# A fused GroupNorm attention and linear attention kernel: orders and shares of the elementwise work redrawn, four sets of statistics for five

## The chip, the cores and the metric

The kernel runs on one core of a Trainium2 chip. The metric is the device time of one execution in microseconds (us). A core has five engines with a queue each: TensorE (PE; its weight loads are shown apart as PEld), VectorE (DVE), ScalarE (ACT), GpSimd (POOL) and SyncE (SP, here only DMA issues). Each engine works through its queue in the order in which it is written; engines wait for one another by semaphores.

## The reference

Two blocks on eight images of 16 x 16 positions and 128 channels, float32. A group has 4 channels, a head of the second block 16.

```python
# block 1: GroupNorm, attention over the 256 positions, residual
h = group_norm(x, gn_scale, gn_bias)          # 32 groups, eps 1e-5
q, k, v = h @ wq + bq, h @ wk + bk, h @ wv + bv
attn = softmax(q @ k^T * C**-0.5, axis=-1)
x1 = (attn @ v) @ wo + bo + x
# block 2: linear attention with 8 heads of 16, residual
q, k, v = split(x1 @ w_qkv + b_qkv)
q = softmax(q, axis=-1)                       # over the 16 of a head
k = softmax(k, axis=-2)                       # over the 256 positions
out = (k^T v applied to q, head by head) @ w_out + b_out
y = x1 + out * sigmoid(gamma) + beta
```

## The kernel before

Everything lies on the chip at once: 128 channels on the partitions, and image b (0 to 7) as 256 columns. The host gives x already transposed. For every image the same chain runs; the images follow one another through it, offset in time.

Block 1 for an image b: `channel_stats` (VectorE) takes the statistics of the channels. The images are grouped into sets (`STAT_SETS`); for a set, `spread_stats` (VectorE) lays the statistics out by a mask, `gather` (TensorE) sums them over each group, `group_stats` and `add_eps` (VectorE) give mean and variance, `set_rstd` (GpSimd) the reciprocal root. `h_norm` (VectorE) writes hT. The product of q and k weights is folded into one matrix a, so that scores are hT^T (a hT): `u_product` makes a hT, `s_product` the scores. Images other than 0 do this in two-part float32r: a tensor t is split into t_hi (a cast: `h_high`, `u_high`, `x1T_high`) and t_lo = t - t_hi (`h_low`, `u_low`, `x1T_low`), and a product is the sum of three. Then `s_max` (VectorE), `s_exp` (ScalarE, with the sums), `s_recip` (VectorE), `normal_probs` (the product of probabilities and reciprocals), `p_transposes` (TensorE), `pT_copy` (ScalarE), `att_product` (TensorE) with the values from `val_product` and `val_copy`, and `x1_sum` (VectorE), which writes x1T.

Block 2, images 0 to 5 in pairs, 6 and 7 alone: `q_product` and `kT_product` in two-part form from x1T_hi and x1T_lo; q is biased (`q_bias`), turned (`q_turn`), and goes through the softmax of its heads: `q_maxima`, `q_shift`, `q_exp`, `q_sums`, `q_recip`, `q_normal`, `q_turn_back`. k goes through `k_max`, `k_exp_t`, `k_transposes`, `k_copy`; `v_product`, `v_copy`; `ctx_product`, `ctx_mask`, `m_product`, `m_copy`, `y_product`. At the end `y_sum` adds sigmoid(gamma) times the product to y_all, into which `x1_plus_bias` has put x1T plus the output's bias, and SyncE stores the image.

The order on each engine is written out by hand as a list of calls at the end of each engine's function, with `wait_ge` on the semaphores between. Several kinds of step can run on either of two engines and exist twice (`h_low`, `x1T_low`, `normal_probs`, `q_normal`, `x1_plus_bias` on VectorE and GpSimd; `val_copy`, `h_high`, `x1T_high`, `q_bias` on VectorE and ScalarE). Before, VectorE has for instance `h_low` of images 2 and 7, `h_high` of 4 and 6, `x1T_low` of 0 to 4 and `normal_probs` of 3; no step of GpSimd reads a PSUM bank; what reads one is VectorE's or ScalarE's. Bank numbers (`U_PS` and so on) say in which of the eight PSUM banks a product goes.

Of the kernel before, what the change touches and what calls it, by code (L numbers as in the profile page):

```python
# [5 lines left out]
F32 = mybir.dt.float32  # L6
F32R = mybir.dt.float32r
ALU = mybir.AluOpType
# [13 lines left out]
def build(nc, xT, w_qk, w_vo, w_one, yT):  # L22
# [9 lines left out]
    STAT_SETS = [(0, 1), (1, 2), (2, 4), (4, 6), (6, 8)]  # L32
# [3 lines left out]
    with ExitStack() as ctx:  # L36
# [12 lines left out]
        neg_half = sb("neg_half", [P, J])  # L49
# [23 lines left out]
        rstd = sb("rstd", [P, B])  # L73
# [28 lines left out]
        A_PS = 2  # L102
        AB_PS = 4
        WVO_PS = 2
        VB_PS = 0
        YB_PS = 0
        GR_PS = 1
        GATHER_PS = [0, 3, 5, 7, 1]
        U_PS = [6, 1, 7, 4, 6, 3, 7, 1]
        S_PS = [3, 7, 2, 0, 4, 6, 2, 1]  # L110
        VAL_PS = [6, 6, 5, 4, 2, 5, 2, 7]
        ATT_PS = [1, 2, 3, 3, 4, 3, 2, 6]
        KT_PS = [0, 0, 7, 0, 4, 0, 2, 1]
        QT_PS = [5, 0, 4, 0, 6, 0, 0, 6]
        V_PS = [5, 0, 0, 0, 3, 0, 7, 0]
        KTR_PS = [6, 0, 5, 0, 5, 0, 7, 5]
        CTX_PS = [3, 1, 4, 0, 6, 1, 5, 4]
        M_PS = [3, 1, 5, 2, 3, 4, 7, 1]
        Y_PS = [7, 3, 4, 3, 6, 0, 5, 2]
        REST_PS = 5  # L120
# [37 lines left out]
        half_ready, eps_ready, ident_ready, groups_ready, heads_ready, sig_plus = (sem(n) for n in ("half_ready", "eps_ready", "ident_ready", "groups_ready", "heads_ready", "sig_plus"))  # L158
        rstd_ready, a_lo_ready, w1_lo_ready, h_lo_ready_pool, pn_ready_pool, qsh_ready = (sem(n) for n in ("rstd_ready", "a_lo_ready", "w1_lo_ready", "h_lo_ready_pool", "pn_ready_pool", "qsh_ready"))
        x1T_lo_ready_pool, x1b_ready_pool, q_ready_pool, sig_exp, a_ready, a_hi_ready = (sem(n) for n in ("x1T_lo_ready_pool", "x1b_ready_pool", "q_ready_pool", "sig_exp", "a_ready", "a_hi_ready"))  # L160
        u_ready, wvo_plain_ready, w1_hi_ready, wvo_ready, h_hi_ready_act, probs_ready = (sem(n) for n in ("u_ready", "wvo_plain_ready", "w1_hi_ready", "wvo_ready", "h_hi_ready_act", "probs_ready"))
        u_hi_ready, val_ready_act, pT_ready, x1T_hi_ready_act, qb_ready_act, kexp_ready = (sem(n) for n in ("u_hi_ready", "val_ready_act", "pT_ready", "x1T_hi_ready_act", "qb_ready_act", "kexp_ready"))
        v_ready, k_ready, qexp_ready, m_ready, place_ready, stats_ready = (sem(n) for n in ("v_ready", "k_ready", "qexp_ready", "m_ready", "place_ready", "stats_ready"))
        bq_ready, spread_ready, sig_ready, mv_ready, a_scaled_ready, h_ready = (sem(n) for n in ("bq_ready", "spread_ready", "sig_ready", "mv_ready", "a_scaled_ready", "h_ready"))
        a_bias_ready, veps_ready, smax_ready, h_lo_ready_dve, val_ready_dve, s_inv_ready = (sem(n) for n in ("a_bias_ready", "veps_ready", "smax_ready", "h_lo_ready_dve", "val_ready_dve", "s_inv_ready"))
        u_lo_ready, h_hi_ready_dve, v_bias_ready, x1T_ready, x1T_lo_ready_dve, pn_ready_dve = (sem(n) for n in ("u_lo_ready", "h_hi_ready_dve", "v_bias_ready", "x1T_ready", "x1T_lo_ready_dve", "pn_ready_dve"))
        x1T_hi_ready_dve, qb_ready_dve, qt_ready, qmax_ready, kmax_ready, kinv_ready = (sem(n) for n in ("x1T_hi_ready_dve", "qb_ready_dve", "qt_ready", "qmax_ready", "kmax_ready", "kinv_ready"))
        y_bias0_ready, y_bias_ready, ctx_ready, x1b_ready_dve, qsum_ready, qinv_ready = (sem(n) for n in ("y_bias0_ready", "y_bias_ready", "ctx_ready", "x1b_ready_dve", "qsum_ready", "qinv_ready"))
        qT_ready, y_ready, q_ready_dve, eps_done, gr_done, a_done = (sem(n) for n in ("qT_ready", "y_ready", "q_ready_dve", "eps_done", "gr_done", "a_done"))
        gather_done, a_bias_done, u_done, wvo_done, s_done, v_bias_done = (sem(n) for n in ("gather_done", "a_bias_done", "u_done", "wvo_done", "s_done", "v_bias_done"))  # L170
        val_done, pT_done, att_done, qT_done, kT_done, v_done = (sem(n) for n in ("val_done", "pT_done", "att_done", "qT_done", "kT_done", "v_done"))
        ktr_done, y_bias_done, ctx_done, m_done, y_done = (sem(n) for n in ("ktr_done", "y_bias_done", "ctx_done", "m_done", "y_done"))
# [5 lines left out]
        def _(sp):  # L178
# [22 lines left out]
            sp.wait_ge(y_ready, 1)  # L201
            store(0)
            sp.wait_ge(y_ready, 2)
            store(1)
            sp.wait_ge(y_ready, 3)
            store(2)
            sp.wait_ge(y_ready, 4)
            store(4)
            sp.wait_ge(y_ready, 5)
            store(3)  # L210
            sp.wait_ge(y_ready, 6)
            store(5)
            sp.wait_ge(y_ready, 7)
            store(6)
            sp.wait_ge(y_ready, 8)
            store(7)
# [3 lines left out]
        def _(pool):  # L220
# [11 lines left out]
            def make_half():  # L232
                pool.memset(neg_half[:, :], -0.5).then_inc(half_ready, 1)

            def make_eps():
                pool.memset(eps_rows[:, :], 0.0).then_inc(pool_set, 1)
                pool.wait_ge(pool_set, 1)
                pool.memset(eps_rows[:, 0:P - P % 3].rearrange("p (h k) -> p h k", k=3)[:, :, 2], EPS * (L // 2) / GC).then_inc(eps_ready, 1)

# [14 lines left out]

            def sigmoid_plus():
                pool.tensor_tensor(sig_d[:, :], sig_e[:, :], one[:, :], ALU.add).then_inc(sig_plus, 1)

# [3 lines left out]

            def a_low():
                pool.tensor_tensor(a_lo[:, :], a_full[:, :], a_hi[:, :].bitcast(F32), ALU.subtract).then_inc(a_lo_ready, 1)

            def w1_low():
                pool.tensor_tensor(w1_lo[:, :], w1_qk, w1_hi[:, :].bitcast(F32), ALU.subtract).then_inc(w1_lo_ready, 1)
# [5 lines left out]
            def normal_probs(b):  # L272
                pool.tensor_tensor(probs[:, b, :, :], probs[:, b, :, :], s_inv[:, b, :].unsqueeze(2).to_broadcast([P, J, L]),  # L273
                                   ALU.mult).then_inc(pn_ready_pool, 1)

            def q_shift(b, n=1):
                pool.tensor_tensor(grouped(several(q, b, n)), grouped(several(q, b, n)), over_heads(several(q_max, b, n)),  # L277
                                   ALU.subtract).then_inc(qsh_ready, 1)
# [4 lines left out]

            def x1_plus_bias(b):
                pool.tensor_tensor(y_all[:, b, :], x1T[:, b, :], y_bias[:, :].to_broadcast([P, L]), ALU.add).then_inc(x1b_ready_pool, 1)

            def q_normal(b, n=1):
                pool.tensor_tensor(grouped(several(q, b, n)), grouped(several(q, b, n)), over_heads(several(q_inv, b, n)),  # L288
                                   ALU.mult).then_inc(q_ready_pool, 1)

            make_half()
            make_eps()
# [3 lines left out]
            make_heads()  # L296
            pool.wait_ge(sig_exp, 1)
# [29 lines left out]
            pool.wait_ge(s_inv_ready, 5)
# [965 lines left out]
```

## Time and profile before

| what | us |
|---|---|
| median of three runs | 59.2 |
| lowest and highest of them | 59.1, 59.27 |
| the profiled execution, its own time | 59.3 |
| its span, first to last instruction | 57.3 |
| busy time of PE, PEld, DVE, ACT, POOL | 51.4, 46.2, 51.3, 38.4, 33.0 |

The profile is of one execution. Its span is 2.0 us shorter than its own time. Busy time is the time in which an engine had an instruction in work; matmuls overlap and their ends are modelled. The records of neighbouring instructions of one engine overlap by a little, so that a step in a row of steps takes somewhat less than its record. The chain of waits is the work that ended last, followed back from the last instruction to what released each.

### The profile page before, as it was taken

Reading aid. Unit: us, or ns where it says so; the run is one execution under the profiler, and the core shown is the slowest. Engines: PE = TensorE matmul, PEld = TensorE weight load, DVE = VectorE, ACT = ScalarE, POOL = GpSimd, SP = SyncE. Lnnn points to the kernel's source line nnn. Section 1 sums busy time; section 2 is a strip of 40 time slices with the busy share of each in tenths; the row PEclk is TensorE's granted clock in tenths of the full one; section 3 lists DMA queues with packets and bytes.
Section 4 is the critical chain, followed back from the end, with each engine's and each line's share of the span. In section 5 each row is a group of like instructions: output and inputs, shape, how many; then the busy total and the mean of one; then the engine's idle time right before and its main releaser. Section 6 shows DMA issues by size and latency. Waiting matters only on the chain.

```text
span 57.3 us, 1062 instructions
## 1 busy us (share of the span) xinstructions
PE 51.4 (90%) x345; PEld 46.2 (81%) x345; DVE 51.3 (90%) x145; ACT 38.4 (67%) x113; POOL 33.0 (58%) x54
## 2 busy tenths in 40 slices
PE   4979399999999999999999999599999999999900
PEld 4969159969999989896788999489999999999600
DVE  2455999999999999999999999999999999999940
ACT  1811217787799999784629999964995597766100
POOL 5791518999875950473009897997779053364000
PEclk9999999999999999999999999999999999999999
DMA  0679840000000000000000000000000502000273
GB/s 0 175 246 286 234 162 0 0 0 0 6 11 0 0 0 6 0 0 0 0 0 0 0 0 0 0 11 0 0 0 0 183 0 92 0 0 0 92 251 115
DMA packets 2740, 2.68 MB, mean 47 GB/s; under 512 B 304, under 2 KB 2608, under 8 KB 2736
## 3 DMA queue, kind: packets, MB, share of 16 engines
q1 hardware_dynamic: 2592, 2.49, 13.5%
q10 hardware_dynamic: 144, 0.14, 0.8%
q8 instruction: 2, 0.03, 0.3%
q14 instruction: 2, 0.02, 0.1%
HBM read 1.58 MB, written 1.05 MB: 46 GB/s over the span
## 4 chain that ended last, share of the span: by engine, by line
DVE 58%; PE 28%; DMA 6%; SPq 1%; issue 1%
DVE neg_smax L629 8%; DVE hT L618 6%; DMA xT_all<-in_x 6%; DVE x1T_lo L657 5%; PE bank L1075 5%; DVE uT_lo L642 5%; PE bank L1062 5%; DVE x1T L653 4%; PE bank L1083 4%; DVE stats L591 4%; PE bank L1080 3%; DVE y_all L706 3%; PE bank L1049 3%; DVE q_max L674 2%; DVE vals L636 2%; DVE q L671 2%
## 5 line engine op out<-in xcount | busy, mean ns | idle before, releaser
L273 POOL TENSOR_TENSOR probs<-probs,s_inv 128x512 f32<-128x512 f32 x7 | 7.5, 1077 | 7.7 <-DVE s_inv L639 7.5
L396 ACT ACTIVATE probs<-bank,neg_smax 128x256 f32<-128x256 f32 x16 | 7.4, 472 | 1.1 <-DVE neg_smax L629 1.0
L1049 PE MATMUL bank<-probsT,vals 128*128 128x256 f32 x32 | 8.1, 379 | 0.0
L407 ACT ACTIVATE probsT<-bank 128x512 f32<-128x512 f32 x8 | 4.8, 602 | 2.0 <-PE bank L1043 2.0
L1049 PEld LDWEIGHTS bank<-probsT,vals 128*128 128x128 f32 x32 | 5.6, 190 | 0.6
L277 POOL TENSOR_TENSOR q<-q,q_max 128x512 f32<-128x512 f32 (+1 forms) x5 | 4.5, 893 | 2.5 <-DVE q_max L674 2.4
L629 DVE TENSOR_REDUCE neg_smax<-bank 128x2 f32<-128x512 f32 x8 | 5.4, 676 | 0.0
L260 POOL TENSOR_TENSOR rstd<-mv,neg_half 128x2 f32<-128x2 f32 (+1 forms) x5 | 3.2, 649 | 3.3 <-DVE mv L610 1.8
L1043 PE MATMUL bank<-ident,probs 128*128 128x128 f32 x32 | 4.8, 272 | 0.0
L1037 PE MATMUL bank<-wvo,hT 128*128 128x128 f32 x32 | 4.7, 278 | 0.1
L591 DVE BATCH_NORM_STATS2 stats<-xT_all 128x6 f32<-128x256 f32 x8 | 3.2, 411 | 1.6 <-DMA xT_all<-in_x 1.6
L269 POOL TENSOR_TENSOR hT_lo<-hT,hT_hi 128x256 fp32r<-128x256 f32 x5 | 4.1, 831 | 0.8 <-DVE hT_hi L647 0.8
L990 PE MATMUL bank<-x1T_hi,w_hi 128*128 128x512 f32 (+1 forms) x10 | 3.9, 394 | 0.6 <-DVE x1T_lo L657 0.6
L990 PE MATMUL bank<-hT_hi,uT_hi 128*128 128x256 f32 x14 | 4.4, 314 | 0.0
L288 POOL TENSOR_TENSOR q<-q,q_inv 128x512 f32<-128x512 f32 (+1 forms) x4 | 3.4, 842 | 1.8 <-DVE q_inv L700 1.8
L1037 PEld LDWEIGHTS bank<-wvo,hT 128*128 128x128 f32 x32 | 4.1, 191 | 0.3 <-DVE hT L618 0.3
L1075 PE MATMUL bank<-k_exp,v 128*128 128x128 f32 x32 | 4.3, 278 | 0.0
L417 ACT ACTIVATE kT_exp<-bank,neg_kmax 128x256 f32<-128x256 f32 x8 | 3.8, 479 | 0.8 <-DVE neg_kmax L677 0.7
L1062 PEld LDWEIGHTS bank<-one_s,x1T 128*128 128x128 f32 x32 | 4.1, 191 | 0.2
L1062 PE MATMUL bank<-one_s,x1T 128*128 128x128 f32 x32 | 4.2, 275 | 0.0
L1083 PE MATMUL bank<-qT,m_s 128*128 128x256 f32 x16 | 4.2, 384 | 0.0
L1043 PEld LDWEIGHTS bank<-ident,probs 128*128 128x128 f32 x32 | 3.8, 140 | 0.3
(123 smaller groups left out, 166.3 us busy)
## 6 DMA issues: line engine op xcount, KB each, us to landing
xT_all<-in_x SPq DMA_DIRECT2D x8, 128.0 KB, 3.2
out_y<-y_all SPq DMA_DIRECT2D x8, 128.0 KB, 1.8
one_s<-in_w_one SPq DMA_DIRECT2D x1, 256.0 KB, 3.5
qk_s<-in_w_qk ACTq DMA_DIRECT2D x1, 134.0 KB, 2.8
vo_s<-in_w_vo SPq DMA_DIRECT2D x1, 128.0 KB, 3.3
```

What stands on the lines that cost most here:

```text
L273: pool.tensor_tensor(probs[:, b, :, :], probs[:, b, :, :], s_inv[:, b, :].unsqueeze(2).to_broadcast([P, J, L]), ALU.mult).then_inc(pn_read ...
L396: e = act.activation(probs[:, b, j, :], full(S_PS[b])[:, j, :], ACT.Exp, bias=neg_smax[:, b, j:j + 1], accum_out=s_sum[:, b, j:j + 1])
L407: act.activation(probsT[:, b, :, :], full(S_PS[b]), ACT.Copy).then_inc(pT_ready, 1)
L591: dve.bn_stats(stats[:, b, :], xT_all[:, b, :]).then_inc(stats_ready, 1)
L629: dve.tensor_reduce(neg_smax[:, b, :], full(S_PS[b]), AX_X, ALU.max, negate=True).then_inc(smax_ready, 1)
L990: pe.matmul(out_ps, w_hi, m_hi, start=True, stop=False)
L1037: m = pe.matmul(pairs(VAL_PS[b])[:, j, :], hT[:, b, j * P:(j + 1) * P], wvo[:, :], start=True, stop=True)
L1043: t = pe.transpose(full(S_PS[b])[:, k, j * P:(j + 1) * P], probs[:, b, j, k * P:(k + 1) * P], ident[:, :])
L1049: m = pe.matmul(wide(ATT_PS[b]), vals[:, b, k, :], probsT[:, b, k, :], start=(k == 0), stop=(k == J - 1))
L1062: m = pe.matmul(blocks(V_PS[b], n)[:, i, :], several(x1T, b, n)[:, i * P:(i + 1) * P], w1_v, start=True, stop=True)
L1075: m = pe.matmul(square(CTX_PS[b]), v1[:, b, j * C:(j + 1) * C], k_exp[:, b, j * C:(j + 1) * C], start=(j == 0), stop=(j == J - 1))
L1083: pe.matmul(wide(Y_PS[b]), m_s[:, b, :], qT[:, b, :], start=True, stop=True).then_inc(y_done, 1)
```

## The change

The computation stays the same; what changes is which engine does a step and in which order each queue stands.

- Statistics: the sets are images 0; 1 and 2; 3 and 4; 5 to 7 (before: 0; 1; 2 and 3; 4 and 5; 6 and 7). Each set has a spread, a gather, an added eps and a reciprocal root of its own.
- VectorE to ScalarE: `val_copy` of 0, 2 and 3 (1 comes to VectorE), `h_high` of 4 and 6, `q_bias` of 0 and 1, `x1T_high` of 3 and 5 (4 comes to VectorE).
- VectorE to GpSimd: `x1T_low` of 0 and 1, `normal_probs` of 3, `q_normal` of 4 and 5, `x1_plus_bias` of 6, `scale_bq`. The `h_low` of VectorE are now those of 3 and 5.
- ScalarE to VectorE: the cast `w1_high`, `m_copy` of 0. GpSimd to VectorE: `q_shift` of 4 and 5.
- On every engine the order is another, the banks too; TensorE has lost its one filler matmul after the start; the last image stored is 6.

```diff
-    STAT_SETS = [(0, 1), (1, 2), (2, 4), (4, 6), (6, 8)]
+    STAT_SETS = [(0, 1), (1, 3), (3, 5), (5, 8)]
...
+            def scale_bq():
+                pool.wait_ge(spread_set, 1)
+                pool.tensor_scalar(spread[:, BQ_SET, 0:1], vec(BQ), SCALE, None, ALU.mult).then_inc(bq_ready, 1)
...
             pool.wait_ge(sig_exp, 1)
             sigmoid_plus()
-            pool.wait_ge(mv_ready, 2)
-            set_rstd(0)
             pool.wait_ge(a_hi_ready, 1)
             a_low()
+            pool.wait_ge(mv_ready, 1)
+            set_rstd(0)
             pool.wait_ge(veps_ready, 1)
...
+            def w1_high():
+                dve.tensor_copy(w1_hi[:, :], w1_qk).then_inc(w1_hi_ready, 1)
...
+            def m_copy(b):
+                dve.tensor_scalar(m_s[:, b, :], square(M_PS[b]), k_inv[:, b:b + 1], None, ALU.mult).then_inc(m_ready_dve, 1)
...
+            def q_shift(b, n=1):
+                dve.tensor_tensor(grouped(several(q, b, n)), grouped(several(q, b, n)), over_heads(several(q_max, b, n)),
+                                   ALU.subtract).then_inc(qsh_ready_dve, 1)
```

VectorE at the start, from the sigmoid to hT of image 0, before (mv is the aggregation of `group_stats`, spread the layout of `spread_stats`):

```order
L604 RECIPROCAL sig<-sig_d 128x1
L591 BN_STATS stats<-xT_all 128x6
L610 BN_AGGR mv<-bank3 128x2
L614 SCALAR_TENSOR_TENSOR a_full<-bank1,qk_s,a_plain 128x128
L610 BN_AGGR mv<-bank0 128x2
L591 BN_STATS stats<-xT_all 128x6 x2
L599 TENSOR_TENSOR spread<-stats,place 128x48
L618 TENSOR_SCALAR hT<-xT_all,mv,rstd 128x256
```

and after:

```order
L614 RECIPROCAL sig<-sig_d 128x1
L617 SCALAR_TENSOR_TENSOR a_full<-bank2,qk_s,a_plain 128x128
L604 BN_STATS stats<-xT_all 128x6
L624 BN_AGGR mv<-bank0 128x2
L604 BN_STATS stats<-xT_all 128x6
L609 TENSOR_TENSOR spread<-stats,place 128x48
L604 BN_STATS stats<-xT_all 128x6
L628 TENSOR_SCALAR a_bias<-bank3,qk_s 128x1
L609 TENSOR_TENSOR spread<-stats,place 128x48
L631 TENSOR_SCALAR hT<-xT_all,mv,rstd 128x256
```

a_full now stands ahead of the statistics of image 2, one aggregation is gone from in front of hT, and a_bias and a second spread have come there.

GpSimd in the first half, from the low part of the a matrix on, before (hT_lo is `h_low`, probs `normal_probs`):

```order
L263 TENSOR_TENSOR a_lo<-a_full,a_hi 128x128
L260 TENSOR_TENSOR rstd<-mv,neg_half 128x2
L260 TENSOR_TENSOR rstd<-mv,neg_half 128x1
L266 TENSOR_TENSOR w1_lo<-one_s,w1_hi 128x256
L260 TENSOR_TENSOR rstd<-mv,neg_half 128x2
L269 TENSOR_TENSOR hT_lo<-hT,hT_hi 128x256 x2
L273 TENSOR_TENSOR probs<-probs,s_inv 128x512
L269 TENSOR_TENSOR hT_lo<-hT,hT_hi 128x256 x2
```

and after:

```order
L263 TENSOR_TENSOR a_lo<-a_full,a_hi 128x128
L267 TENSOR_TENSOR rstd<-mv,neg_half 128x1
L267 TENSOR_TENSOR rstd<-mv,neg_half 128x2 x2
L270 TENSOR_TENSOR hT_lo<-hT,hT_hi 128x256 x2
L274 TENSOR_TENSOR probs<-probs,s_inv 128x512
L278 TENSOR_TENSOR w1_lo<-one_s,w1_hi 128x256
L270 TENSOR_TENSOR hT_lo<-hT,hT_hi 128x256
L267 TENSOR_TENSOR rstd<-mv,neg_half 128x3
```

a_lo now stands ahead of the first rstd, and w1_lo behind the first probs product, with two hT_lo ahead of both.

VectorE where block 2 has begun, around the x1T_lo of image 4, before:

```order
L665 CAST x1T_hi<-x1T 128x256
L681 RECIPROCAL k_inv<-k_sum 128x2
L653 SCALAR_TENSOR_TENSOR x1T<-bank4,v_bias,xT_all 128x256
L684 SCALAR_TENSOR_TENSOR y_bias0<-bank0,qk_s,sig 128x1
L688 TENSOR_TENSOR y_bias<-y_bias0,qk_s 128x1
L691 TENSOR_TENSOR ctxT<-bank3,same_head 128x128
L694 TENSOR_SCALAR y_all<-x1T,y_bias 128x256
L657 TENSOR_TENSOR x1T_lo<-x1T,x1T_hi 128x256
```

and after:

```order
L639 TENSOR_REDUCE neg_smax<-bank1 128x2
L684 RECIPROCAL k_inv<-k_sum 128x2
L693 TENSOR_TENSOR ctxT<-bank6,same_head 128x128
L687 TENSOR_REDUCE q_sum<-q 128x32
L670 TENSOR_TENSOR x1T_lo<-x1T,x1T_hi 128x256
L690 RECIPROCAL q_inv<-q_sum 128x32
L699 TENSOR_SCALAR m_s<-bank3,k_inv 128x128
```

The cast to x1T_hi and the y_all sum no longer stand close ahead of that x1T_lo; q_inv of images 2 and 3, for which GpSimd's next step then waits, stands behind it.

## Rows read from the trace of the kernel before

**Rows 1.** Chain that ended last: start us, us, engine, tile and line.

```profile
36.26 0.76 DVE x1T_lo L657
...
37.16 0.47 PE bank L990
...
44.95 0.22 PE bank L1080 x2
...
53.22 1.78 DVE y_all L706 x4
```

**Rows 2.** Busy time by stretch: stretch, its length, engines (instructions), granted clock, DMA.

```profile
core 0: us, PE busy (x) PEld busy (x) DVE busy (x) ACT busy (x) POOL busy (x), PEclk, DMA share, GB/s
7.00:10.50 3.50, 3.34 (x18) 2.65 (x19) 3.50 (x17) 1.86 (x6) 2.06 (x4) 1.00 0.22 79
10.50:37.10 26.60, 25.89 (x183) 23.16 (x181) 26.53 (x69) 22.45 (x70) 17.67 (x21) 1.00 0.01 1
37.10:53.20 16.10, 16.04 (x117) 15.33 (x118) 15.46 (x42) 11.79 (x35) 9.27 (x13) 1.00 0.08 25
```

**Rows 3.** Timeline of VectorE and GpSimd: start us, us, engine, line, operation.

```profile
11.51 0.41 DVE L632 TENSOR_TENSOR hT_lo<-hT,hT_hi 128x256 fp32r<-128x256 f32 x1
...
17.81 2.21 POOL L273 TENSOR_TENSOR probs<-probs,s_inv 128x512 f32<-128x512 f32 x2 [0.92 <-DVE s_inv L639]
...
19.41 0.89 DVE L632 TENSOR_TENSOR hT_lo<-hT,hT_hi 128x256 fp32r<-128x256 f32 x1
20.22 0.28 DVE L647 CAST hT_hi<-hT 128x256 fp32r<-128x256 f32 x1
...
48.08 0.34 DVE L694 TENSOR_SCALAR y_all<-x1T,y_bias 128x256 f32<-128x256 f32 x1
```

**Rows 4.** The line that writes hT: shortest, median, longest duration in ns.

```profile
L618 DVE TENSOR_SCALAR hT<-xT_all,mv,rstd x8: 397/408/822, 6.9 to 17.6; 128x256 f32<-128x256 f32 x8
```

**Rows 5.** Groups by line, VectorE, shapes apart: count, busy us, mean ns, idle before.

```profile
L618 DVE TENSOR_SCALAR hT<-xT_all,mv,rstd 128x256 f32<-128x256 f32 x8 | 4.0, 524 | 0.0
...
L657 DVE TENSOR_TENSOR x1T_lo<-x1T,x1T_hi 128x256 fp32r<-128x256 f32 x5 | 3.2, 659 | 0.0
...
L632 DVE TENSOR_TENSOR hT_lo<-hT,hT_hi 128x256 fp32r<-128x256 f32 x2 | 1.3, 652 | 0.0
L665 DVE CAST x1T_hi<-x1T 128x256 fp32r<-128x256 f32 x3 | 1.3, 429 | 0.0
...
L694 DVE TENSOR_SCALAR y_all<-x1T,y_bias 128x256 f32<-128x256 f32 x2 | 1.1, 530 | 0.0
...
L647 DVE CAST hT_hi<-hT 128x256 fp32r<-128x256 f32 x2 | 0.9, 456 | 0.0
```

**Rows 6.** Groups by line, shapes apart: steps that move, on VectorE and ScalarE.

```profile
L636 DVE COPY vals<-bank 128x256 f32<-128x256 f32 x4 | 1.6, 394 | 0.0
...
L661 DVE TENSOR_TENSOR probs<-probs,s_inv 128x512 f32<-128x512 f32 x1 | 0.7, 680 | 0.0
...
L410 ACT ACTIVATE x1T_hi<-x1T 128x256 fp32r<-128x256 f32 x5 | 2.1, 419 | 0.0
...
L413 ACT ACTIVATE qc<-bank,qk_s 128x512 f32<-128x512 f32 x2 | 1.4, 690 | 0.6 <-PE bank L992 0.5
```

**Rows 7.** Chain that ended last, VectorE's steps at the start.

```profile
5.73 0.17 DVE mv L610
5.90 0.20 DVE a_full L614
...
6.88 0.11 DVE spread L599
...
7.48 0.13 DVE a_bias L622
```

**Rows 8.** Timeline around hT of image 0, three engines.

```profile
6.88 0.46 POOL L263 TENSOR_TENSOR a_lo<-a_full,a_hi 128x128 fp32r<-128x128 f32 x1
6.95 0.54 DVE L618 TENSOR_SCALAR hT<-xT_all,mv,rstd 128x256 f32<-128x256 f32 x1
7.54 0.70 PE L1013 MATMUL bank<-hT,a_full 128*128 128x256 f32 x2
```

More of the change, by code:

```diff
@@ L654, in x1_sum, with x1T_high @@
                                          op0=ALU.add, op1=ALU.add).then_inc(x1T_ready, 1)
+            def x1T_high(b):
+                dve.tensor_copy(x1T_hi[:, b, :], x1T[:, b, :]).then_inc(x1T_hi_ready_dve, 1)
             def x1T_low(b):
@@ new lines, in _ @@
+            k_max(2, 2)
+            dve.wait_ge(ctx_done, 1)
+            ctx_mask(1)
+            dve.wait_ge(q_ready, 1)
+            q_turn_back(0, 2)
+            dve.wait_ge(s_done, 8)
+            s_max(7)
+            dve.wait_ge(kexp_ready, 2)
+            k_recip(2, 2)
+            dve.wait_ge(ctx_done, 2)
+            ctx_mask(0)
+            dve.wait_ge(qexp_ready, 2)
+            q_sums(2, 2)
+            x1T_low(4)
+            dve.wait_ge(qsum_ready, 2)
+            q_recip(2, 2)
@@ L1050, in att_product, with kT_product @@
                 m.then_inc(att_done, 1)
+            def kT_product(b, n=1):
+                split_product(wide(KT_PS[b], n), w1_hi[:, C:2 * C], w1_lo[:, C:2 * C], several(x1T_hi, b, n),
+                              several(x1T_lo, b, n)).then_inc(kT_done, 1)
             def q_product(b, n=1):
@@ L1054, in q_product, with k_transposes @@
                               several(x1T_lo, b, n)).then_inc(qT_done, 1)
-            def kT_product(b, n=1):
-                split_product(wide(KT_PS[b], n), w1_hi[:, C:2 * C], w1_lo[:, C:2 * C], several(x1T_hi, b, n),
-                              several(x1T_lo, b, n)).then_inc(kT_done, 1)
+            def k_transposes(b, n=1):
+                for i in range(n * J):
+                    t = pe.transpose(blocks(KTR_PS[b], n)[:, i, :], several(kT_exp, b, n)[:, i * P:(i + 1) * P], ident[:, :])
+                t.then_inc(ktr_done, 1)
             def v_product(b, n=1):
@@ L1063, in v_product @@
                 m.then_inc(v_done, 1)
-            def k_transposes(b, n=1):
-                for i in range(n * J):
-                    t = pe.transpose(blocks(KTR_PS[b], n)[:, i, :], several(kT_exp, b, n)[:, i * P:(i + 1) * P], ident[:, :])
-                t.then_inc(ktr_done, 1)
-            def y_bias_product():
-                pe.matmul(square(YB_PS), wout, vec_from(BV1), start=True, stop=True).then_inc(y_bias_done, 1)
             def ctx_product(b):
@@ L1100, in _ @@
             u_product(0)
-            pe.wait_ge(spread_ready, 4)
-            gather(3)
             pe.wait_ge(vo_in, 16)
```

999 lines of the change are left out of this document (481 added, 518 removed).

## The prediction, written before the change was run

> **What bounds the kernel now.** I read the chain of waits first. From the arrival of the third image to 36.26 us it is VectorE work almost throughout; its last VectorE piece there is the x1T_lo at 36.26, and from 37.16 on it is TensorE work up to the four final y_all sums at 53.22 [rows 1]. So VectorE seems to bound the first two thirds and TensorE the last one. The busy times of three stretches correct that: TensorE is busy 3.34 of 3.50 us (7.0 to 10.5), 25.89 of 26.60 (10.5 to 37.1) and 16.04 of 16.10 (37.1 to 53.2), at a granted clock of 1.00 in all three [rows 2]. TensorE therefore stands still for only 0.16 + 0.71 + 0.06 = 0.93 us after 7.0 us. The chain names VectorE because VectorE has no idle time either, but what VectorE gives up comes back only as far as TensorE can use it. This caps the change.
>
> Where VectorE loses time shows when equal shapes are kept apart. A step with two SBUF inputs, or with one input and its output both in SBUF, has two durations. hT_lo takes 0.41 us at 11.51 and 0.89 at 19.41; a cast takes 0.28 at 20.22; y_all <- x1T takes 0.34 at 48.08 [rows 3]; the median hT is 408 ns and the longest 822 [rows 4]. The long hT_lo of 19.41 lies on two GpSimd products that run from 17.81 to 20.02, and ends 0.28 us after them [rows 3]. So the loser waits to the end of the other's whole instruction, and a lost race costs up to the length of that.
>
> The sum of this loss, count times (mean less undisturbed): hT 8 x (524 - 408) = 0.93; x1T_lo 5 x (659 - 410) = 1.25; hT_lo 2 x (652 - 410) = 0.48; the casts 3 x (429 - 280) + 2 x (456 - 280) = 0.80; y_all <- x1T 2 x (530 - 340) = 0.38 us. Together 3.8 us [rows 3 to 5].
>
> **The change, part by part.**
>
> *Work leaves VectorE.* Two vals copies (2 x 0.39), the one probs product (0.68), two x1T_lo (2 x 0.41), three casts less the one for w1_hi (2 x 0.28), the q bias of images 0 and 1 (0.69 by ScalarE's form of it), one y_all <- x1T (0.34): 3.9 us; one q product leaves and one q subtraction of the same shape comes. m_s of image 0 comes, about 0.28. Net some 3.6 us of records; neighbours overlap by about 0.08, so near 3 us [rows 3, 5, 6]. ScalarE and GpSimd take that over.
>
> *The locked steps.* VectorE has 18 steps of the lockable large kinds instead of 24. In the order of the three excerpts they stand where GpSimd's next step waits for something VectorE has yet to produce: hT_lo(3), hT(4) and the w1_hi cast come before or just behind the s_inv that releases GpSimd's first probs product; x1T_lo(4) stands ahead of the q_inv for which GpSimd waits. I followed both queues with the durations of before and find about 1.5 us of lock left of 3.8 (mainly hT_lo(3) behind GpSimd's hT_lo(2), 0.4, and x1T_lo(2) between two probs products, 0.4); an estimate, bounded by 0 and 3.8. It matters only where TensorE waits for the step, and by that reckoning VectorE has idle time from about 19 us on.
>
> *The wait at 37 us.* TensorE's only large wait ends with x1T_lo(4): its products begin at 37.16 [rows 1]. That step stood behind a locked cast and a locked y_all sum and was locked itself. In the new order the cast is earlier, the y_all sum later, and GpSimd rests. The wait goes; with the smaller ones at most 0.93 us come back [rows 2].
>
> *The start.* Both orders begin with the statistics of image 2, whose data land at 5.3 us. Until hT(0) VectorE loses one aggregation (0.17) and a_full (0.20, now earlier) and gains a_bias (0.13) and a spread product (0.11): 0.13 us less, by the steps of the chain [rows 7]. hT(0) took 0.54 us beside a_lo, which GpSimd began at 6.88; a_lo now precedes rstd(0), so hT(0) takes 0.41: 0.13 less [rows 4, 8]. The uT product of image 0 thus starts 0.26 us before 7.54 [rows 8], and what hangs on it as much earlier. If a_lo now holds up rstd(0), whose operation it precedes, this gain is lost: a_full needs nothing of image 2, so I take a_lo to be done by then. Bounds: -0.26 to +0.1.
>
> *One gather fewer.* Four sets need four gathers; TensorE ran a pair of 128x128 records like it in 0.22 us at 44.95 [rows 1]. Between hT(0) and the first values that pair was on its path: -0.22. The dropped filler matmul stood in idle time and counts nothing.
>
> *New waits.* An order as densely packed as this one left 0.06 us idle in 16.1 (37.1 to 53.2) [rows 2]; over the 43 us after 10.5 that is about 0.2. The tightest places I found are the kT product of images 4 and 5 behind x1T_lo(4), the uT product of image 4 behind GpSimd's hT_lo(4), and the last context products behind ScalarE's k_exp copies, with under 0.2 us in hand each. Bounds: 0 to 0.9, as each of these could cost a half of a large step.
>
> *How much room TensorE has, by another count.* In 10.5 to 37.1 the matmul rows leave 0.71 us, the rows of weight loads 26.60 - 23.16 = 3.44 us [rows 2]. The Trainium skill, Perfetto Trace Analysis, Identifying the Most-Contended Engine, calls matmul busy time a poor measure of headroom and asks for that of weight loads; by it up to 3.44 us could come back there. I keep 0.71: in this stretch one load of 128 columns often serves a matmul of 256 or 512, so that the share of the loads says little there.
>
> Sum: -0.26 - 0.22 - 0.93 + 0.2 = -1.2 us. The profiled execution took 59.3 us, its span 57.3 and 2.0 around it, which the change leaves; it lies 0.1 above the median 59.2 of three runs. 59.2 - 1.2 = **58.0 us**, 2% faster. All edits of stores, banks and semaphores have one answer, nothing: the last y_all sums and their stores keep their count and order of engines.
>
> **The rivals.**
>
> *A, ScalarE becomes the bound; slower.* ScalarE is busy 22.45 of 26.60 us in 10.5 to 37.1, idle 4.15 [rows 2]. In that stretch it gains two vals copies (0.39 each, as on VectorE), an hT_hi and an x1T_hi (0.42 each) and a q bias (0.69): 2.3 us of records, some 2.0 net [rows 6]. With the stretch shorter by 0.9 us its idle time falls to about 1.2. Its queue is strict: uT_hi(7), for instance, stands ahead of the v1 copies and k_exp of images 2 and 3 and waits for a product that TensorE issues late. If its waits still need the 4.15 us of before, everything behind is 2.9 us late: 58.0 + 2.9 = 60.9. It decides against the change once ScalarE's waits exceed 1.2 + 1.2 = 2.4 us. Against it: most of its waits of before were for VectorE, which now runs ahead.
>
> *B, the locks move instead of going.* GpSimd gets more work (a probs product, two x1T_lo, a y_all sum). If as much is lost as before, VectorE is still relieved by 3 us, but TensorE waits as before, and only the start without its lock share and the gather remain: -0.13 - 0.22, 58.8 us. Against it: 18 steps instead of 24 and the positions above.
>
> *C, TensorE has the room that the weight loads show.* If its first stretch can be filled like 37.1 to 53.2, where the loads are busy 15.33 of 16.10 (95%) [rows 2], that stretch shrinks to 23.16 / 0.95 = 24.3 us, 2.3 instead of 0.71 less: 58.0 - 1.6 = 56.4 us. This is the result of the rule above. Against it: the matmul rows there follow each other with hardly a gap.
>
> **How the numbers follow.** Forecast 58.0 with its own bounds, 57.4 (no new waits, and gaps under the modelled matmul ends worth 0.4) to 58.6: 0.64. A: 0.12, of which some 0.03 ends within 0.3% of 59.2 and 0.08 above it. B: 0.17, of which 0.02 within 0.3%. C: 0.07. A difference of 0.3% (0.18 us) is about what a measurement of this kernel can tell from none. Faster 0.87, same 0.05, slower 0.08. The range takes in B and leaves out C and most of A: 57.3 to 59.0.
>
> **What would show it.** Right: the uT product of image 0 starts near 7.3 us; TensorE's idle time after 7 us falls below 0.4; the means of hT, x1T_lo, hT_lo and the casts on VectorE fall towards 0.41, 0.41, 0.41 and 0.28; VectorE has idle time of 2 us or more before 37 us, with no product of TensorE waiting for x1T_lo. Wrong: TensorE waits that end with ScalarE's probsT, kT_exp or uT_hi (A); two-valued durations as before (B); TensorE finishing its products earlier than 52 us (C). The sum fails if a_lo now delays rstd(0), or if a single wait over 0.5 us appears that I have not named.

## The result, and the profile after

The changed kernel takes 56.7 us (median of 4 runs, 56.58 to 56.75) against 59.23 us (4 runs, 59.1 to 59.27): a ratio of 0.957, 95% interval 0.955 to 0.959, so 2.5 us or 4.3% less. The forecast was 58.0 us with a range of 57.3 to 59.0: the direction was right, the size was not, and the time lies below the range. It is near the 56.4 us of rival C, which had been given 0.07. Each time of an experiment below is the median of that kernel's undisturbed executions and each ratio is to the kernel before, run again beside it (medians of 59.24 to 59.45 us); only the profiled execution of the first experiment was a disturbed one (59.53 us, granted clock 0.97).

The head of the page after: span, busy time of each engine (share, instructions), and the shares of the chain of waits.

```profile
span 55.0 us, 1049 instructions
...
PE 50.0 (91%) x342; PEld 45.9 (84%) x342; DVE 45.8 (83%) x134; ACT 38.9 (71%) x117; POOL 35.3 (64%) x58
...
PE 79%; DMA 7%; SPq 6%; DVE 2%; issue 1%
```

VectorE, which read 51.3 us of busy time (90% of the span of 57.3) before, is down to 45.8. The chain of before went through VectorE for 58% of the span; now 79% of it is TensorE. In order of time it is TensorE without a gap from 8.39 to 51.84 us (start, us, what; the middle left out):

```profile
4.54 3.81 DMA vo_s<-in_w_vo
8.39 0.49 PE bank L1010 x2
8.88 0.97 PE bank L1016 x4
9.85 1.34 PE bank L1024 x12
```

The busy times by stretch, which answer to [rows 2]; the two stretches of 24.80 and 15.60 us hold 186 and 117 of TensorE's records, and those of 26.60 and 16.10 before held 183 and 117:

```profile
10.50:35.30 24.80, 24.80 (x186) 23.43 (x185) 21.56 (x61) 22.04 (x69) 17.31 (x20) 1.00 0.01 2
35.30:50.90 15.60, 15.60 (x117) 14.76 (x115) 15.42 (x44) 12.20 (x37) 11.48 (x16) 1.00 0.10 34
```

For the account I take a stretch with equal work at both ends: from the scores of image 0 to the last product for y, 315 matmul records in each kernel. First before, then after (the same columns):

```profile
8.90:54.50 45.60, 44.81 (x315) 40.75 (x313) 44.87 (x120) 35.64 (x107) 28.54 (x35) 1.00 0.04 13
```

```profile
8.72:52.27 43.55, 43.54 (x315) 40.54 (x313) 39.66 (x110) 36.20 (x111) 30.21 (x38) 1.00 0.05 16
```

This stretch gives 45.60 - 43.55 = 2.05 us. The matmul rows of before leave 45.60 - 44.81 = 0.79 us idle, yet 2.05 came back: 1.26 us of standing still lay under rows that read as busy. The weight loads add up to the same in both, 40.75 and 40.54 us.

Where that time was shows in another view of the same trace, the waits of the weight loads (PEld: what waited, for whom; us in total, times, longest). Before, from 8.7 us on:

```profile
PEld bank L990 <- issue: 0.8, 1, 0.8
PEld bank L990 <- DVE uT_lo L642: 0.5, 1, 0.5
PEld bank L990 <- DVE hT_lo L632: 0.4, 2, 0.2
PEld bank L1037 <- DVE hT L618: 0.3, 1, 0.3
PEld bank L990 <- DVE x1T_lo L657: 0.3, 1, 0.3
```

and the matmuls of the same stretch:

```profile
PE bank L990 <- DVE x1T_lo L657: 0.6, 1, 0.6
```

The loads waited 2.3 us in six places (the 0.8 is the wait at 37 us, which the matmul view gives as 0.6), five of them for a step of VectorE, and by the matmul view the sixth, too. After, a single one of 0.2 us or more is left, at 51.1 us, and it is for no engine:

```profile
PEld bank L1074 <- issue: 0.3, 1, 0.3
```

One of the places, before, shows how a matmul row covers it (timeline; the hT_lo that is waited for is the long one of 19.41 [rows 3]):

```profile
19.75 0.60 PE L1043 MATMUL bank<-ident,probs 128*128 128x128 f32 x4
...
20.35 0.19 PEld L990 LDWEIGHTS bank<-hT_hi,a_hi 128*128 128x128 f32 x1 [0.24 <-DVE hT_lo L632]
20.35 0.38 PE L990 MATMUL bank<-hT_hi,a_hi 128*128 128x256 f32 x1
```

and the same four transposes and their successor after, where nothing waits:

```profile
17.89 0.60 PE L1034 MATMUL bank<-ident,probs 128*128 128x128 f32 x4
18.25 0.37 PE L981 MATMUL bank<-hT_hi,a_hi 128*128 128x256 f32 x1
```

The four transposes read 0.60 us both times. After, the next matmul starts 0.36 us behind their start; before, 0.60. The row reaches 0.24 us past the moment at which the next product can begin, and a wait of that length vanishes under it. The Trainium skill (Perfetto Trace Analysis, Identifying the Most-Contended Engine) says that matmul busy time is not a good measure of how close a kernel is to its limit, and asks, among other things, for the busy share of the weight loads. On the first this trace agrees: 0.79 us idle where 2.05 came back. The share alone would have promised too much: the loads leave 45.60 - 40.75 = 4.85 us before and still 3.01 after. Their waits, 2.3 us before and 0.3 after, come near what came back.

A step of VectorE is called locked here when it stands still beside a step of GpSimd, as in the prediction. The lockable shapes after (by line, shapes apart: count, busy us, mean ns, idle before), which answer to [rows 5]:

```profile
L631 DVE TENSOR_SCALAR hT<-xT_all,mv,rstd 128x256 f32<-128x256 f32 x8 | 3.0, 404 | 0.0
...
L670 DVE TENSOR_TENSOR x1T_lo<-x1T,x1T_hi 128x256 fp32r<-128x256 f32 x3 | 1.5, 493 | 0.0
...
L645 DVE TENSOR_TENSOR hT_lo<-hT,hT_hi 128x256 fp32r<-128x256 f32 x2 | 0.9, 436 | 0.0
...
L667 DVE CAST x1T_hi<-x1T 128x256 fp32r<-128x256 f32 x2 | 0.6, 292 | 0.0
L709 DVE TENSOR_SCALAR y_all<-x1T,y_bias 128x256 f32<-128x256 f32 x1 | 0.6, 554 | 0.0
```

Before, the means were 524, 659, 652, 429 and 530 ns [rows 5]; all but the last fell. By the undisturbed durations of the prediction, what is left is 3 x (493 - 410) + 2 x (436 - 410) + (554 - 340) = 0.5 us of 3.8, and 0.5 us more in a step that had not been locked before (the y_bias sum, below).

### The profile page after: what moved, and what is told of

Read it like the earlier page. It is cut to its first block, busy times and chain, and to the rows that moved or that the text cites. A ratio compares the mean times of both kernels' runs of the same rounds, so it can differ in the third digit from the quotient of the medians.

```text
span 55.0 us, 1049 instructions
## 1 busy us (share of the span) xinstructions
PE 50.0 (91%) x342; PEld 45.9 (84%) x342; DVE 45.8 (83%) x134; ACT 38.9 (71%) x117; POOL 35.3 (64%) x58
## 4 chain that ended last, share of the span: by engine, by line
PE 79%; DMA 7%; SPq 6%; DVE 2%; issue 1%
PE bank L1040 13%; PE bank L981 8%; PE bank L982 8%; PE bank L983 8%; DMA vo_s<-in_w_vo 7%; PE bank L1063 7%; PE bank L1024 6%; PE bank L1058 6%; PE bank L1034 6%; SPq L180 6%; PE bank L1074 6%; PE bank L1068 3%; PE bank L1053 3%; PE bank L1016 2%; DVE y_all L716 2%; PE bank L1010 1%
## 5 line engine op out<-in xcount | busy, mean ns | idle before, releaser
L274 POOL TENSOR_TENSOR probs<-probs,s_inv 128x512 f32<-128x512 f32 x8 | 8.7, 1090 | 2.9 <-DVE s_inv L649 2.9
L289 POOL TENSOR_TENSOR q<-q,q_inv 128x512 f32<-128x512 f32 (+1 forms) x5 | 4.4, 886 | 4.0 <-DVE q_inv L690 4.0
L285 POOL TENSOR_TENSOR q<-q,q_max 128x512 f32<-128x512 f32 (+1 forms) x4 | 3.4, 843 | 2.6 <-DVE q_max L681 2.6
L1063 PE MATMUL bank<-k_exp,v 128*128 128x128 f32 x32 | 4.8, 279 | 0.0
L663 DVE SCALAR_TENSOR_TENSOR x1T<-bank,v_bias,xT_all 128x256 f32<-128x256 f32 x8 | 3.8, 478 | 1.0 <-PE bank L1040 1.0
L293 POOL TENSOR_TENSOR y_all<-x1T,y_bias 128x256 f32<-128x256 f32 x7 | 4.7, 685 | 0.0
L281 POOL TENSOR_TENSOR x1T_lo<-x1T,x1T_hi 128x256 fp32r<-128x256 f32 x5 | 3.7, 730 | 1.1 <-ACT x1T_hi L419 1.1
L1063 PEld LDWEIGHTS bank<-k_exp,v 128*128 128x128 f32 x32 | 4.2, 191 | 0.1
L422 ACT ACTIVATE qc<-bank,qk_s 128x512 f32<-128x512 f32 (+1 forms) x5 | 3.1, 614 | 1.6 <-PE bank L983 1.6
L716 DVE SCALAR_TENSOR_TENSOR y_all<-bank,sig,y_all 128x256 f32<-128x256 f32 x8 | 3.8, 480 | 0.5 <-PE bank L1074 0.4
```

Source lines behind the costliest of these rows:

```text
L716: dve.scalar_tensor_tensor(out=y_all[:, b, :], in0=wide(Y_PS[b]), scalar=sig[:, :], in1=y_all[:, b, :], op0=ALU.mult, op1=ALU.add).then_in ...
L1063: m = pe.matmul(square(CTX_PS[b]), v1[:, b, j * C:(j + 1) * C], k_exp[:, b, j * C:(j + 1) * C], start=(j == 0), stop=(j == J - 1))
```

## The experiments

Two theories stood against each other. **L**: VectorE stood still beside GpSimd's steps, TensorE waited for VectorE, and the change took that away. **M**: what counts is the work that left VectorE. A further question, **H** against **R**, was whether TensorE's rows of before hid room (H) or could be taken as they read (R). Of longer edits the code shows a part.

**Locks out of the kernel before, first try.** Order and split stay; GpSimd's tile-wide products are left out, and powers of a few columns stand in their places (`same_time(2)` is one of 128x2):

```
-                pool.tensor_tensor(hT_lo[:, b, :], hT[:, b, :], hT_hi[:, b, :].bitcast(F32),
-                                   ALU.subtract).then_inc(h_lo_ready_pool, 1)
+                same_time(2).then_inc(h_lo_ready_pool, 1)
...
+            pool.memset(x1T_lo[:, 5:8, :].bitcast(F32), 0.0).then_inc(zero_pool, 1)
```

> The kernel before, in its own order and with its own split of the work, but GpSimd's products over whole SBUF tiles (h_lo, x1T_lo, w1_lo, probs, q shift, q product, y_all) are replaced by powers of 2 to 4 columns that take GpSimd about as long; those products are left out, and their tiles hold zeros or the value before the step. Theory L (VectorE stood still beside GpSimd's tile-wide steps, and TensorE waited for VectorE): VectorE's hT falls from 524 to about 400 ns and x1T_lo from 659 to about 410, TensorE's stretch from the scores of image 0 to the last y product falls from 45.6 to 44.0 to 44.6 us, and the time from 59.2 to 57.2 to 58.2 us. Theory M (the some 3.6 steps that left VectorE are what counted): the means fall as well, but the time stays at 58.8 us or above.

Measured: 58.05 us, ratio 0.979 (0.975 to 0.983). The means fell as expected (x1T_lo 418 ns), but hT did not, and its first instance says why (timeline):

```profile
7.23 0.46 POOL L271 TENSOR_TENSOR a_lo<-a_full,a_hi 128x128 fp32r<-128x128 f32 x1
7.30 1.46 DVE L631 TENSOR_SCALAR hT<-xT_all,mv,rstd 128x256 f32<-128x256 f32 x1
...
7.62 0.74 POOL L311 MEMSET x1T_lo<- 128x768 f32 x1
8.30 0.31 POOL L312 MEMSET w_lo<- 128x256 f32 x1
```

hT of image 0 took 1.46 us beside the fills that I had added on GpSimd: here a fill, which reads nothing, locked too, and three GpSimd steps in a row kept VectorE out until the last of them ended (8.61). The 58.05 us lie in the range of L and not in that of M, but with this start the kernel says little on the size.

**The same without the fills.** The products that are left out are read as constants:

```
-                    m = split_product(wide(U_PS[b], n), a_hi[:, :], a_lo[:, :], several(hT_hi, b, n), several(hT_lo, b, n))
+                    m = split_product(wide(U_PS[b], n), a_hi[:, :], a_lo[:, :], several(hT_hi, b, n),
+                                      several(hT_lo, b, n) if b in (2, 7) else zeros[:, 0:n * L])
```

> As the first kernel without GpSimd's tile-wide products (the kernel before, order and split as they were, the same products left out and replaced by powers of 2 to 4 columns), but without the fills by GpSimd and ScalarE that held back its start: the products that are left out are read as constant zeros, or as x1T in the sum of y. In the first one a fill of 128x768 on GpSimd lay beside hT of image 0, which took 1.46 us, and the first scores came at 10.63 us instead of 8.90. Theory L (the standing still of VectorE is nearly all of what the change gained): with the start back at 8.8 to 8.9 us, 56.5 to 57.3 us. If the standing still is only the half that the first one showed (58.05 us, its start set aside), 57.7 to 58.2 us, and the moved work or the order has the rest.

Measured: 57.02 us, ratio 0.960 (0.956 to 0.963): L. GpSimd is about as busy as before (32.4 against 33.0 us). The lockable steps, and the product that came at 37.16 before [rows 1]:

```profile
L620 DVE TENSOR_SCALAR hT<-xT_all,mv,rstd 128x256 f32<-128x256 f32 x8 | 3.1, 406 | 0.2 <-POOL rstd L267 0.2
...
L659 DVE TENSOR_TENSOR x1T_lo<-x1T,x1T_hi 128x256 fp32r<-128x256 f32 x5 | 2.1, 419 | 0.1
...
L667 DVE CAST x1T_hi<-x1T 128x256 fp32r<-128x256 f32 x3 | 0.9, 287 | 0.0
```

```profile
9.11 1.10 PE L1030 MATMUL bank<-hT,uT 128*128 128x256 f32 x4
...
35.11 0.47 PE L994 MATMUL bank<-x1T_hi,w_hi 128*128 128x512 f32 x1
...
50.43 1.95 PE L1088 MATMUL bank<-qT,m_s 128*128 128x256 f32 x8
```

The scores of image 0 come 0.21 us later than before (two fills on VectorE stand ahead of the statistics); from there to the last products 9.11 to 50.43 = 41.32 us against 8.90 to 52.53 = 43.63 before. That is 2.3 us with the old order, the old split and all 24 large steps still on VectorE. Matched matmul by matmul, the time is gained in a few places: 0.5 us up to the val product behind hT at 12.71, 0.25 behind hT_lo at 20.35, 0.45 around x1T_lo and uT_lo at 26.5 to 27.8, 0.8 at 37.16, and 0.3 spread over the rest. They are the places of the weight loads' waits.

**Moved work alone.** The kernel before with four PSUM-reading steps moved to ScalarE (what leaves VectorE):

```
-            dve.wait_ge(val_done, 3)
-            val_copy(0)
...
-            val_copy(3)
...
-            val_copy(2)
...
-            q_bias(0, 2)
```

> The kernel before with four steps that read PSUM (the val copies of images 0, 3 and 2 and the q bias of images 0 and 1) taken from VectorE to ScalarE; GpSimd's work and its order stay. VectorE has some 1.8 us less to do, ScalarE some 2 us more. Theory M (moved work is what counted): 57.6 to 58.5 us. Theory L (the standing still counted): 58.8 to 59.3 us, since VectorE's remaining steps stay as long as before (hT near 520 ns, x1T_lo near 650). Above 59.5 us, ScalarE is the bound, as the prediction's rival A had it.

Measured: 59.24 us, ratio 0.999 (0.997 to 1.001): M falls, for these four steps in the old order. VectorE has four steps less, but TensorE waits nearly everywhere that it waited (only the two short waits for hT_lo are gone, and TensorE ends 0.14 us earlier):

```profile
PEld bank L990 <- issue: 0.8, 1, 0.8
PEld bank L990 <- DVE uT_lo L648: 0.5, 1, 0.5
PEld bank L1037 <- DVE hT L624: 0.3, 1, 0.3
PEld bank L990 <- DVE x1T_lo L663: 0.3, 1, 0.3
```

VectorE's two casts of hT take 572 ns there instead of 456 [rows 5]: part of what was taken away was lost again beside GpSimd.

**One late step alone.** The kernel before, x1T_lo(4) ahead of the y_all sum:

```
+            dve.wait_ge(x1T_hi_ready_act, 3)
+            x1T_low(4)
             dve.wait_ge(y_bias_ready, 1)
             x1_plus_bias(3)
-            dve.wait_ge(x1T_hi_ready_act, 3)
-            x1T_low(4)
```

> The kernel before with one exchange on VectorE: the y_all sum of image 3 stands behind x1T_lo of image 4 instead of ahead of it, so x1T_lo, for which TensorE waits near 37 us, comes some 0.4 to 0.5 us earlier. If waits of TensorE for single late steps add up to what the new order gained, the time falls by 0.3 to 0.6 us, to 58.6 to 58.9. If TensorE's stretches that read as wholly busy hide the same lateness somewhere else, or the next late step takes its place, it falls by under 0.2.

Measured: 58.88 us, ratio 0.994 (0.991 to 0.997). The wait "issue: 0.8" falls to 0.2, TensorE is 0.62 us ahead at 37 us, and 0.44 of it is left at the end: one exchange of two instructions, without a step less, is worth about a sixth of the change. That x1T_lo is still locked there (0.79 us); it only begins earlier.

**Room under the rows, before and after.** Four val products computed twice, in either kernel:

```
-                for j in range(J):
+                for j in [*range(J)] * (2 if b in (1, 3, 4, 5) else 1):
```

> The kernel before with the value products of images 1, 3, 4 and 5 each computed twice into the same place: 16 matmuls more, some 1.76 us of TensorE by the mean of such a product (0.44 us an image). Theory H (the record shows TensorE busy while it waits; the stretch holds room that the matmul rows hide, some 1.3 us and 0.8 of visible waits): the time rises by under 0.9 us. Theory R (the matmul rows are right and the only room is the 0.8 us of visible waits): it rises by 1.0 to 1.8 us.

> The changed kernel with the value products of images 1, 3, 4 and 5 each computed twice into the same place: 16 matmuls more, some 1.76 us of TensorE by the mean of such a product (0.44 us an image). If TensorE has no room left in the changed kernel, the time rises by 1.5 to 1.8 us, to 58.2 to 58.5. If its rows still hide room, as the kernel before's may, it rises by under 1.0.

Measured: before 60.04 us, ratio 1.012 (1.009 to 1.015), that is 0.77 us for 1.76 us of work; after 58.46 us, ratio 0.987 (0.982 to 0.991), that is 1.76 us for 1.76 us. H holds for before: 1.0 us of the added products went into waits that the matmul rows don't show; their one wait, at 37 us, stayed 0.6, while the weight loads' waits for hT, hT_lo and x1T_lo, 0.3 + 0.4 + 0.3, are gone from the trace. The kernel after had no room for these products.

**Locks back into the kernel after.** Seven extra GpSimd steps, once as powers of two columns (shown), once as subtractions of 128x256 tiles:

```
+            def extra(n):
+                for _ in range(n):
+                    pool.tensor_tensor(w_out[:, w_at[0], 0:2], w_in[:, :], w_exp[:, :], ALU.pow)
```

> The changed kernel with seven more GpSimd steps, powers of two columns of their own, ahead of places where GpSimd waits (s_inv of images 1 to 3, the maxima of q of one and the sums of q of another). They cost GpSimd time without touching VectorE's access to SBUF. Expected, by either theory, 56.7 to 56.9 us: GpSimd has the room. This is the base for the kernel with tile-wide subtractions in the same places.

> The changed kernel with the same seven places of GpSimd filled by subtractions of 128x256 tiles (0.4 us each, 2.8 us in sum) instead of powers. Theory L (tile-wide steps beside VectorE's two-input and SBUF-only steps make VectorE late, and TensorE with it): 0.3 to 1.0 us above the kernel with powers, with VectorE's hT, casts or x1T_lo longer there. If VectorE's room in the changed kernel (45.8 us busy of 55.0) takes the standing still up, under 0.2 us above it.

Measured: powers 56.69 us, ratio 0.957 (0.954 to 0.961); tiles 57.69 us, ratio 0.975 (0.971 to 0.979). GpSimd is about as busy in both (40.3 and 40.9 us; a subtraction took 0.83 us in the mean, not the 0.4 expected, and a power 0.76), and the times differ by 1.00 us. The first of the seven, with tiles and then with powers:

```profile
11.29 0.91 POOL L264 TENSOR_TENSOR w_out<-xT_all 128x256 f32<-128x256 f32 x1
...
11.53 0.82 DVE L648 TENSOR_SCALAR hT<-xT_all,mv,rstd 128x256 f32<-128x256 f32 x1
```

```profile
11.29 0.94 POOL L264 TENSOR_TENSOR w_out<-w_in,w_exp 128x2 f32<-128x2 f32 x1
...
11.53 0.40 DVE L648 TENSOR_SCALAR hT<-xT_all,mv,rstd 128x256 f32<-128x256 f32 x1
```

Same start, nearly the same length on GpSimd; hT takes 0.82 or 0.40 us. So at those seven places a GpSimd without tile-wide steps is worth 1.0 us: what it does there decides, not how long. The new waits of TensorE's weight loads are not all for VectorE:

```profile
PEld bank L1051 <- POOL probs L282: 0.4, 1, 0.4
...
PEld bank L1041 <- DVE hT L648: 0.2, 1, 0.2
```

At 16.7 us TensorE is 0.49 us late; it fell behind at the val products of 12.3 and 16.6, both just behind a locked hT (the trace puts the first wait, 0.2, down to a copy of ScalarE that is no later than with powers). Another 0.4 comes at 20.29, where it waits for a product of GpSimd itself: the subtraction ahead of that product took 1.06 us beside VectorE's hT_lo, where the one at 15.72 had taken 0.74. The standing still goes both ways.

The Trainium skill (SBUF — State Buffer, SBUF: two separate sides) says that GpSimd's steps and those of VectorE that have two SBUF inputs or run in a two-port mode share a port pair, which one of them holds for its whole instruction. The tiles and the fills agree with it, the powers of two columns do not, and here the measurement decides.

**Five sets instead of four, after.**

```
-    STAT_SETS = [(0, 1), (1, 3), (3, 5), (5, 8)]
+    STAT_SETS = [(0, 1), (1, 3), (3, 5), (5, 6), (6, 8)]
```

> The changed kernel with five sets of statistics, images 5 and then 6 to 7, instead of four with images 5 to 7: one gather matmul (0.22 us), one spread, one sum with eps and one power more. If TensorE is the bound without a gap behind the scores of image 0, the time rises by 0.15 to 0.3 us. If the gather lies in room, under 0.1. Above 0.4 the finer sets' extra steps on GpSimd and VectorE delay the normalised images as well.

Measured: 57.29 us, ratio 0.967 (0.962 to 0.971), 0.6 us above after. TensorE is 0.35 us later by the uT product of image 2, behind the two gathers, and 0.45 later at the end; the rest lies outside the span, in half of the runs (below). A set costs more than its gather of 0.22 us; which of its other steps has the rest was not separated.

**Work back onto VectorE, after.** Three val copies returned from ScalarE, first at these places:

```
             val_copy(5)
+            val_copy(3)
...
             m_copy(0)
+            dve.wait_ge(val_done, 8)
+            val_copy(6)
+            val_copy(7)
```

> The changed kernel with three val copies (images 3, 6 and 7, some 0.42 us each) moved from ScalarE back to VectorE: steps that read PSUM, so GpSimd's work doesn't lengthen them. Theory L (the amount of work on VectorE isn't what counts, it has 9 us of room): 56.6 to 56.9 us. Theory M (VectorE's load is what the change gained by): 57.2 us or more, about the 1.3 us that it has to do more, less its room nearby.

Measured: 57.13 us, ratio 0.963 (0.960 to 0.967): 0.4 above after, between both theories. TensorE waits in two new places for VectorE:

```profile
PEld bank L979 <- DVE vals L636: 0.4, 1, 0.4
...
PEld bank L979 <- DVE hT_lo L639: 0.2, 1, 0.2
```

The hT_lo of image 5 stood behind the copy of image 3, and the q product waited for both other copies. So the copies were placed anew:

```
             x1_sum(1)
+            val_copy(3)
...
             x1T_low(4)
+            dve.wait_ge(val_done, 7)
+            val_copy(6)
```

> The changed kernel with the same three val copies (images 3, 6 and 7) on VectorE as in the kernel before this one, 1.2 us more for VectorE, but at other places of its order: image 3 behind x1T of image 1, where VectorE waits 0.66 us, image 6 behind x1T_lo of image 4 and image 7 behind the copy of m; the q product of images 4 and 5 waits for the copy of image 6 alone. With the first places TensorE came 0.2 us late twice, where the steps behind the copies (h_lo of image 5) and the copies themselves (ahead of the q product) ended too late. If only places count, 56.6 to 56.9 us, no wait of the weight loads for VectorE. If the amount of work on VectorE counts, 57.0 us or more again.

Measured: 57.01 us, ratio 0.958 (0.954 to 0.962); the span is 55.3 us against 55.0 after. In this kernel the copy of image 3 reads its bank after the attention product of image 1 has taken it, so image 3's values aren't the reference's; the steps and their lengths are. From the scores of image 0 up to 40 us TensorE is nowhere over 0.02 us later than in after: the copy of image 3 cost nothing, and the other two nothing up to there. Then it is late once, by 0.33 us:

```profile
PEld bank L1067 <- DVE ctxT L687: 0.5, 1, 0.5
```

My expectation ("only places count") fell, and so did M: the copies of images 6 and 7 made VectorE late for the context mask behind them; in 35.3 to 50.9 us VectorE was busy 15.42 of 15.60 us even without them (windows above). Here load counted where VectorE was full, and cost nothing where it was not.

**A start redrawn, after.**

```
+            dve.wait_ge(gather_done, 1)
+            group_stats(0)
             dve.wait_ge(a_ready, 1)
...
             h_norm(0)
+            dve.wait_ge(x_in[3], 16)
+            channel_stats(3)
```

> A candidate that may beat both: the changed kernel with its start redrawn, so that the mean and variance of image 0 come first on VectorE, its rstd ahead of a_lo on GpSimd, hT of image 0 ahead of the statistics of images 3 and 4, u of image 0 ahead of the third gather, and the weights of vo loaded ahead of images 6 and 7. If TensorE is the bound from the scores of image 0 on, an earlier start goes into the time one to one: scores of image 0 at 7.95 to 8.4 us instead of 8.72, time 55.9 to 56.4 us. If the normalised images 1 to 3 or the later gather come too late then, TensorE waits there and the time stays at 56.5 to 56.9; above that, the start has turned into a loss.

Measured: 57.13 us, ratio 0.963 (0.959 to 0.966), 0.4 us slower than after. The scores of image 0 came at 8.55 us, 0.17 earlier, but hT of images 1 to 3 began at 9.51 instead of 8.93, and one wait took more than was won:

```profile
PEld bank L982 <- POOL hT_lo L270: 0.3, 1, 0.3
```

No version tried beats the changed kernel.

## Why the prediction was wrong in size, step by step

**The cap on TensorE's waits (0.93 us): the step that failed.** The prediction took TensorE's standing still from the idle time of matmul rows, 0.16 + 0.71 + 0.06 us, and let "what VectorE gives up" come back only that far. The stretch from the scores of image 0 gave 2.05 us. The waits of the weight loads, 2.3 us, were in the trace of before, and name the steps that are waited for. The prediction did weigh the loads, by their busy share, and set the result aside as rival C because the matmul rows "follow each other with hardly a gap". That was the error: rows that reach up to 0.24 us past the moment at which the next product can begin follow each other without a gap whether TensorE waits that long or not. The chain of waits, 58% on VectorE, had pointed there too. Rival C's mechanism held: its stretch of 24.3 us comes near the 24.80 us measured with three records more, and the loads are busy 94% of it (95% assumed). That its 56.4 us is only 0.3 off is partly luck, since it keeps terms of the sum that did not come (below). TensorE's last product ends at 52.26 us (54.48 before), just outside the sign set for C.

**The lock.** The mechanism was right, and the experiments show it from both sides: without GpSimd's tile-wide products the kernel before runs its TensorE stretch 2.3 us faster, and seven tile-wide steps added to the kernel after cost 1.0 us. The estimate of 1.5 us left was too high; the rows show about 1.0. All of it mattered only through the few places where TensorE waits. Rival B (58.8 us) is out. How the 2.05 us of the change itself divide between steps no longer locked and steps that merely stand earlier was not separated: 2.3 us come with the old order and no lock, 0.4 with one exchange and the locks left.

**The moved work.** VectorE went from 51.3 to 45.8 us busy; some 2.8 of these 5.5 are lock, and the 2.7 left are near the 3 us foreseen. Half of such a move alone, in the old order, gave nothing (59.24 us), and 1.2 us put back into the kernel after cost 0.3 to 0.4. So the prediction was nearly right to give it no term of its own.

**The wait at 37 us.** It went, as said. Alone it gives 0.4 us.

**The start (-0.26).** The uT product of image 0 starts at 7.45 instead of 7.28, 0.09 us earlier than before [rows 8]. The rows after, GpSimd and VectorE:

```profile
5.96 0.45 POOL L263 TENSOR_TENSOR a_lo<-a_full,a_hi 128x128 fp32r<-128x128 f32 x1 [1.02 <-ACT a_hi L389]
...
6.37 0.58 POOL L267 TENSOR_TENSOR rstd<-mv,neg_half 128x1 f32<-128x1 f32 x1
...
6.99 0.41 DVE L631 TENSOR_SCALAR hT<-xT_all,mv,rstd 128x256 f32<-128x256 f32 x1
```

hT takes 0.41 us instead of 0.54: that half came. The other did not, by the risk that was named: a_lo held up rstd until 6.37, though mv was there at 6.04. To the scores of image 0 the gain is 0.18.

**One gather fewer (-0.22).** Wrong place: behind the scores of image 0 each kernel has one gather, so there was nothing to save there. In the kernel after a further set does cost, 0.45 us of TensorE's time.

**New waits (+0.2).** Of the three tight places named, none shows a wait. The one that came, the 0.3 us of the weight loads at 51.1 us, stands among the last products for y; that it is about as large as the term is luck. VectorE's idle time before 37 us, "2 us or more", is 3.2 us in 10.5 to 35.3.

**ScalarE as the bound (rival A).** Out: from the scores of image 0 on TensorE has no wait that ends with ScalarE, which is busy 22.04 of 24.80 us.

**The time around the span.** The sum left its 2.0 us untouched. It is 1.7 after, and that is 0.3 of the gain; no run shows why. In sum, for the profiled executions (59.3 to 56.7 us): 0.18 to the scores, 2.05 to the last product, under 0.1 at the end, 0.3 around the span.

## What to carry over

Ask for TensorE's standing still in the waits of the weight loads, not in the gaps of matmul rows; then name the step behind each of these waits, since those are the steps to move. On VectorE keep the steps whose operands lie in SBUF alone away from GpSimd's tile-wide steps, fills included. Steps that read PSUM were not longer beside them (before, uT_lo took 0.47 us beside a probs product at 18.35 and 0.47 beside none at 23.01), nor was hT beside a power of two columns (0.40). Moving 1.8 us of work off an engine that read 90% busy gave nothing while its late steps stayed late.

## What was not expected of the hardware

- A GpSimd fill locked VectorE like a product does (hT 1.46 us beside fills of 128x768 and 128x256), and three GpSimd steps that followed each other closely kept hT out until the last one ended; this was seen once. Powers of 2 to 4 columns, 0.84 us long in the mean, locked nothing (hT 406 ns, x1T_lo 419).
- A step of one column was locked like a large one. After, the y_bias sum of 128x1 with two SBUF inputs took 660 ns, where it had taken 173 before; it ends at 37.60, with the product of GpSimd beside it (37.58):

```profile
36.52 1.06 POOL L289 TENSOR_TENSOR q<-q,q_inv 128x512 f32<-128x512 f32 x1 [2.06 <-DVE q_inv L690]
...
36.94 0.66 DVE L706 TENSOR_TENSOR y_bias<-y_bias,qk_s 128x1 f32<-128x1 f32 x1
```

- The time outside the profiled span differs between the two programs. Runs of the kernel after and of the kernels made from it lie at 1.68 to 1.79 us, those of the kernel before and of the kernels made from it mostly at 1.8 to 2.2; only with five sets half the runs lie at 1.7 and half at 2.04. What sets it was not tried and stays open.
- The lock is mutual (GpSimd's subtraction of 0.74 us took 1.06 beside hT_lo), so with its tile-wide products left out GpSimd also no longer stands still beside VectorE. How the 2.3 us divide between the two directions was not separated; the six waits of the loads in the kernel before were all for steps of VectorE.
